# Second layer of a graph kernel: scores of a pair by one product and one sum, in place of four products with accumulation

**Profiler page.** One profiled execution on the slowest core, in us unless ns is written; L12 is line 12 of the kernel. 1 busy time (PEld: TensorE's weight loads), 2 busy tenths in 40 slices (PEclk: granted clock), 3 DMA queues, 4 the chain that ended last, 5 costly groups with the idle time before them and its releaser, 6 DMA issues.

```text
span 4915.5 us, 109511 instructions
## 1 busy us (share of the span) xinstructions
PE 3811.2 (78%) x25147; PEld 3215.3 (65%) x25147; DVE 3798.1 (77%) x12902; ACT 2960.9 (60%) x7020; POOL 3300.0 (67%) x3637
## 2 busy tenths in 40 slices
PE   7677777777777777776768888888888888887898
PEld 4666666666666666665546666666666667666787
DVE  4788888888888888886756777777777767776788
ACT  1577776777767776674335666566566566665332
POOL 1777777777777777771357777777777777775455
PEclk9888889899998989888978999989889989999999
DMA  6888788888887888883458988888888888886222
GB/s 199 215 216 211 213 211 212 209 211 208 216 211 211 213 210 211 212 213 83 125 164 223 238 233 241 233 237 238 233 232 236 232 232 237 242 237 189 75 80 66
DMA packets 746035, 996.33 MB, mean 203 GB/s; under 512 B 189633, under 2 KB 503169, under 8 KB 745393
## 3 DMA queue, kind: packets, MB, share of 16 engines
q0 software_dynamic: 150224, 410.39, 31.9%
q10 hardware_dynamic: 267552, 328.07, 24.5%
q1 hardware_dynamic: 327616, 250.87, 18.8%
HBM read 862.96 MB, written 125.90 MB: 201 GB/s over the span
## 4 chain that ended last, share of the span: by engine, by line
PE 24%; DVE 21%; DMA 17%; issue 13%; DVEq 11%; POOL 5%; ACT 4%; ACTq 3%; POOLq 1%; SPq 0%
PE ps L1355 23%; DMA acc_d<-acc 14%; DVE score L999 4%; POOL rows L623 3%; DVE rows L987 3%; DVEq L1211 3%; DVE acc L1152 2%; DVEq L1191 2%; ACT oh L728 2%; DVEq L1209 2%; DVE prod L1011 1%; ACT place L716 1%; ACTq L805 1%; DVE msg L1127 1%; DVEq L1140 1%
## 5 line engine op out<-in xcount | busy, mean ns | idle before, releaser
L623 POOL DMA_INDIRECT rows<-kv_d,src_all x1564 | 1528.1, 977 | 667.5 <-issue 458.9
L623 POOL DMA_INDIRECT rows<-x_d,src_all x1564 | 1484.2, 949 | 518.9 <-issue 450.2
L1355 PE MATMUL ps<-place 128*128 128x256 bf16 (+2 forms) x10560 | 1314.7, 274 | 89.8 <-ACT place L721 50.3
L1355 PEld LDWEIGHTS ps<-place 128*128 128x128 bf16 (+1 forms) x10560 | 1121.9, 139 | 273.2 <-issue 82.0
L1355 PE MATMUL ps<-rows,oh 128*128 x3520 | 903.1, 406 | 79.6 <-issue 64.0
L728 ACT ACTIVATE oh<-iota_row,rel 128x128 f32<-128x128 f32 x2640 | 832.0, 387 | 85.2 <-DMA acc_d<-acc 43.9
L1011 DVE SCALAR_TENSOR_TENSOR prod<-rows,ps 128x256 f32<-128x256 f32 x1760 | 637.3, 418 | 308.2 <-PE ps L1355 202.2
L716 ACT ACTIVATE place<-dst_row,node_tab 128x512 f32<-128x512 int32 (+1 forms) x880 | 614.1, 709 | 418.8 <-DMA acc_d<-acc 284.6
L1355 PEld LDWEIGHTS ps<-rows,oh 128*128 128x128 f32 x3520 | 677.4, 200 | 177.3 <-issue 83.8
L721 ACT ACTIVATE place<-place,ones 128x512 f32<-128x512 f32 (+1 forms) x880 | 634.9, 722 | 73.9 <-issue 21.3
L1355 PE MATMUL ps<-msg,oh 128*128 128x132 f32 x3520 | 497.2, 287 | 215.4 <-DVE msg L1127 116.6
(11 more groups left out here) (216 smaller groups left out, 4340.9 us busy)
## 6 DMA issues: line engine op xcount, KB each, us to landing
dst_row<-in_dst_row ACTq DMA_DIRECT2D x880, 256.0 KB
place<-q_d SPq DMA_DIRECT2D x440, 192.8 KB
acc_d<-acc ACTq DMA_DIRECT2D x440, 128.5 KB
ea<-in_eaT SPq DMA_DIRECT2D x440, 128.0 KB
acc_d<-acc ACTq DMA_DIRECT2D x440, 66.0 KB
place<-q_d SPq DMA_DIRECT2D x440, 64.0 KB
rows<-kv_d,src_all POOLq DMA_INDIRECT x1564
rows<-x_d,src_all POOLq DMA_INDIRECT x1564
```

The lines of the kernel that those rows point to most:

```text
L623: pool.indirect_dma_start(out=L.rows[:, t % SLOTS, j, 0:D], out_offset=None, in_=L.table, in_offset=bass.IndirectOffsetOnAxis(ap=src_all[: ...
L1355: return pe.matmul(out_, lhsT=lhsT, rhs=rhs, start=first, stop=last)
```

**Old kernel.**

| | us |
|---|---|
| time, median of 3 runs | 4915.66 |
| lowest and highest | 4904.72, 4921.0 |
| the profiled execution's own time | 4917.23 |
| its span in the profile | 4915.5 |

**Reference program.**

```python
q = linear(x, wq, bq); k = linear(x, wk, bk); v = linear(x, wv, bv)
scores = jnp.sum(q[dst] * k[src], axis=-1) * scale
scores = scores + (edge_weight[:, None] @ we + be)[:, 0]
seg_max = jax.ops.segment_max(scores, dst, num_segments=n)
exp_s = jnp.exp(scores - seg_max[dst])
denom = jax.ops.segment_sum(exp_s, dst, num_segments=n)
attn = exp_s / jnp.maximum(denom[dst], 1e-12)
message = v[src] * attn[:, None]
out = jax.ops.segment_sum(message, dst, num_segments=n)
```

**Change tried.**

`dots` was four instructions, each of which multiplied 256 columns and summed them at once. It becomes `node_products`, one multiplication of 1024 columns into one of two places in the memory of the first layer's edge attributes, and `node_scores`, one sum over the last axis. The sum of pair st - 1 stands at the head of turn st, that of the last pair after turn 7. The semaphore `score` is now raised by the sum.

```diff
-        ea = [sb(f"ea{b}", [P, SUPER]) for b in range(PLACES)]
+        ea_space = sb("ea", [P, PLACES * SUPER])
+        ea = [ea_space[:, b * SUPER:(b + 1) * SUPER] for b in range(PLACES)]
+        node_prod = [ea_space[:, b * JT * D:(b + 1) * JT * D].rearrange("p (j n) -> p j n", j=JT) for b in range(2)]
...
-                def dots(c, par, st):
+                def node_products(c, par, st):
 
                     g, b = CH * c + st, st % 2
-                    x1 = held(x1_rows, slot.pop(g))
                     v.wait_ge(s["landed"], g + 1)
                     v.wait_ge(s["q"], g + 1)
-                    for j in range(JT):
-                        i = v.scalar_tensor_tensor(
-                            out=prod[:, j, :], in0=x1[:, j, 0:D], scalar=1.0, in1=q_ps(L, b)[:, j * D:(j + 1) * D],
-                            op0=ALU.mult, op1=ALU.mult, accum_out=score[par][:, st * JT + j, 0:1])
-                    i.then_inc(s["score"], 1)
+                    v.tensor_tensor(node_prod[b], held(x1_rows, slot.pop(g))[:, :, 0:D],
+                                    q_ps(L, b).rearrange("p (j n) -> p j n", j=JT), ALU.mult)
+
+                def node_scores(c, par, st):
+
+                    v.tensor_reduce(score[par][:, st * JT:(st + 1) * JT, 0], node_prod[st % 2], AX.X, ALU.add)\
+                     .then_inc(s["score"], 1)
...
                             else:
-                                dots(c, par, st)
+                                if st > 0:
+                                    node_scores(c, par, st - 1)
+                                node_products(c, par, st)
...
-                    if scores and L is L0:
-                        scores_of(c, par, CH - 1)
+                    if scores:
+                        (scores_of if L is L0 else node_scores)(c, par, CH - 1)
                     if not scores:
                         accumulate(past, CH - 1)
                     v.drain()
```

**Outcome.** Change in run time: +0.98%.

The kernel after takes 4965.61 us (median of 10 runs, 4956.59 to 4979.42), beside 4917.13 us for the kernel before (10 runs too): ratio 1.0098, 95% interval 1.0082 to 1.0113.

What follows compares the result with a forecast made beforehand. VectorE's scan chain was taken to bound turns 0 and 1, TensorE turns 2 to 7; exposed work of 2.85 us a chunk, 157 us over 55 chunks, gave 5070 us, with 8 chances in 10 for 4985 to 5190.

Steps and rivals of the forecast that it cites:

- The prices: Second layer, each pair: new product and sum some 2.25 us against 1.37 for the four old products, 0.88 us more.
- TensorE's wait for the later semaphore hides: Second layer: TensorE's wait for the later `score` adds nothing, since the sum stands at the head of the next turn.
- The scans: Turns 0 and 1, VectorE's chain on the path: turn 0 0.25 us less, turn 1 0.9 more a chunk.
- The turns 2 to 7: TensorE leads, waits swallow over half of 7 us; exposed: 0.35 in three single-sum turns, 1.15 for the last sum.
- The 0.35: Three turns with a single sum on TensorE: VectorE's work, 3.6 us, passes the turn of 3.26 us by about 0.35.

**Why the prediction was right in its direction and wrong in its size.**

A chunk is eight pairs in the turns 0 to 7. "Scans" is its part up to the end of the past chunk's scans in turn 1, "rest" is what follows, which is the turns 2 to 7 and the few instructions ahead of the next chunk.

The main cause of the outcome: the change makes VectorE pass over every column twice, 407 us more busy time in all, while VectorE had 7.55 us of idle time in the rest of every chunk. 6.53 us of it are filled now (1.02 left), and only 0.86 us a chunk come out, 48 us over 55 chunks. That the cost is the amount of VectorE's work, and not the order of the sums or the later semaphore, is shown with three of the four gathers of each tile left: there the new form with each sum cut to half of its columns, all in the same places, took 0.991 of the unchanged kernel before, as the old form did (0.991), and with the whole sum it took 1.008. What the last sum costs by standing after turn 7 was not measured apart from its length.

- *The prices: right.* Forecast was 2.25 us for product and sum against 1.37 us for the four old instructions; the steps in the trace are 1.13 + 1.14 us.
- *TensorE's wait for the later semaphore hides: right only while VectorE has room.* In the kernel after TensorE waits 82.9 us for the sum from 2600 to 4500 us, where it waited 2.9 us for the four products. With three gathers and half of each sum that wait is 7.3 us (2600 to 4400), though the sum comes one pair later there too. With the sum moved into the turn of its product, behind a drain, the kernel took 5150.67 us, 4.0% over the kernel before: one pair later is by far the better place.
- *The scans: 0.65 us a chunk were forecast, 0.29 measured.* From the product of turn 0 to that of turn 1 the time grew from 3.66 to 4.41 us, 0.75 where 0.9 was forecast. What follows in turn 1 became 0.46 us shorter: 0.24 by the shorter product, and 0.22 because VectorE had waited 0.21 us there for TensorE's last answer to the scan, and no longer does.
- *The turns 2 to 7: 2.2 us a chunk were forecast, 0.57 measured.* This is the step that failed. About 0.35 us in each of three turns with a single sum on TensorE, and 1.15 for the last sum, were added up as if each turn ended for itself, and the turns with two sums only as places that have room. The turns 2, 4 and 6 did lengthen, by 0.48 to 0.69 us, and turn 7 with the last sum by 0.49; but the turns 3 and 5 became shorter than before, by 1.18 and 0.85 us. In turn 5, 0.86 us go with three gathers too, at a granted clock of 1.00 in both kernels: while VectorE was in the turn before, TensorE ran ahead. In turn 3 only 0.20 us go with three gathers; the rest of that gain is told in the last point.
- *The 0.35 was too small by the prediction's own rows.* The turn of 3.26 us held 0.28 us of idle time, so VectorE's work in it was 2.98 us, and 3.86 with 0.88 more: 0.60 over the turn, not 0.35. The turns 4 and 6 measure 3.97 and 3.90 us now. This error lay against the one above it and hid a part of it.
- *What was not seen: TensorE's clock, and the waits, in turn 3 of the kernel before.* In 36 of 53 chunks TensorE had the lower clock for some of that turn, which then took 5.57 us and not 3.72; after the change it is 25 chunks, 4.05 and 3.55 us. Ahead of it, in the scans, TensorE is idle 4.2 us of 11.6 before and 4.5 of 11.9 after. Where the clock was at its upper level through turn 3, the change costs 1.49 us in the rest of a chunk, and with its 0.29 in the scans that would be, as an estimate, 98 us over 55 chunks. With three of four gathers the kernel before became 0.93% faster, its turn 3 fell from 4.97 to 3.91 us (the clock in it rose from 0.79 to 0.91, TensorE's idle time fell from 0.39 to 0.08 us) and the rest of a chunk to 23.73 us, while the kernel after won 0.15%, no more than the noise. There the change costs 1.76%, some 86 us, nearly twice what it did with all gathers. TensorE's busy time fell by 63 us of 3811.2 for the same matmuls, so the greater part of what these gathers cost came as a slower TensorE, the smaller as waits. Which brought the other about was not separated.

How such a wait looks can be read in the timeline of the kernel before, from turn 2 into turn 3 of one chunk: start us, length us, engine, instruction, idle before and its releaser.

```profile
2838.66 0.72 ACT L716 ACTIVATE place<-dst_row,node_tab 128x512 bf16<-128x512 int32 x1 [1.18 <-DMA dst_row<-in_dst_row]
...
2840.08 0.86 ACT L735 ACTIVATE oh<-oh,prob,prob_neg 128x128 f32<-128x128 f32 x2
...
2840.39 0.42 DVE L1011 SCALAR_TENSOR_TENSOR prod<-rows,ps 128x256 f32<-128x256 f32 x1 [0.25 <-SPq L481]
...
2841.15 2.00 PE L1355 MATMUL ps<-rows,oh 128*128 x8 [2.72 <-issue]
```

ScalarE waits 1.18 us for the load of destination rows, so it weighs its half of the edges only up to 2840.94, and TensorE's first sums start behind that, after 2.72 us of idle time. The row names nothing that held them; that it was ScalarE's half is inferred from the order. VectorE itself waits 0.25 us for gathered rows. Over 2600 to 4500 us the idle time of TensorE without a releaser is 61.8 us before; ahead of these sums it is 64.0 us over the whole run before and 11.6 us after.

Of the forecast 157 us, then, some 70 were not there even with the gathers relieved (157 against 86), since coupled turns take up a part of what is put into them, and some 40 more (86 against 48) were offset by what a low clock and waits cost the kernel before, and cost the kernel after less.

What stays open: idle work of 97 us put into the turns 0 and 1 alone cost 22 us with four gathers and some 28 us with three. The scans did grow by 1.6 us a chunk, and TensorE then had less idle time in the rest (0.99 us, where the kernel before has 1.90) and a short turn 3, but which of TensorE's inputs came in time only thanks to the longer scans was not separated. Nor was it separated whether the three gathers help by GpSimd's pace or by the traffic of the transfers, as the run took away both. And the sums of work over the whole rest of a chunk do not give the cost either: idle work of 5.3 us a chunk, put into the turns 2 to 7 of the kernel before where VectorE idled 7.55 us, still cost 57 us.

**What to carry to other kernels.**

Where two engines hand work to each other over a few turns with buffers between, the cost is neither the sum of what single turns have over (157 us forecast, 48 measured) nor only what passes the idle time of the whole stretch. By the latter the change would have cost nothing in the turns 2 to 7, where 17.4 + 7.1 us of VectorE's work stand in 24.93 us, and it cost 0.57 us a chunk. The two are an upper and a lower bound here; a run with idle work in the place in question shows what lies between. Idle time that a releaser from another engine ends can itself hide a wait of that other engine for a transfer; look at the releaser's own waits, and at its granted clock, before calling its side the floor. And splitting a fused product-and-sum into two passes doubled the columns that VectorE walks over; putting the second pass one step later kept that at 1% where it was 4% in place, behind a drain.

**What the runs showed of the hardware that was not expected.**

- Four products of 256 columns with accumulation, each 0.42 us long, and their four accumulator reads of 0.08 us step at 0.34 us: 1.37 us for 1024 columns, little more than the 1.13 us of a product of 1024 columns without a sum. The sum adds 0.24 us in this form.
- The unchanged kernel took 4901.25, 4952.04 and 4960.78 us (medians) on the three chips of the experiments: 1.2% apart, more than what the change costs. Only ratios on one chip could be compared.
- In the kernel before TensorE's 25147 matmuls were busy 3811.2 us, with idle work in VectorE's turns 3868.2, with the sum in place 3910.8, with three gathers 3747.8, while the granted clock from 2600 to 4400 us was 0.91, 0.89, 0.86 and 0.94. Changes on other engines came with up to 100 us more in TensorE's own time.
